# Where q and k of the fourth chunk stand in a software pipeline over graph pairs

### What does this kernel compute?

```python
h = relu(layernorm(x))                              # x: (64, 128, 512)
alpha = softmax(relu((h @ wq) @ (h @ wk).T) * (adj != 0), axis=1)
x = x + alpha @ (h @ weight)
h = relu(layernorm(x))
s = heads(h @ Wq + bq) @ heads(h @ Wk + bk).T / sqrt(32)
s = where(adj == 0, -inf, s)
x = x + (softmax(s) @ heads(h @ Wv + bv)) @ Wo + bo
```

### What was edited?

TensorE makes q and k of the fourth chunk at the end of the step before, behind the third chunk's (for the first pair, ahead of the first step), and o of the pair behind follows straight on t. ScalarE places that chunk at the end of a step as well, and takes the attention output's high parts before it copies t. VectorE takes the first layer norm's statistics for pair g+2 at the start of a step rather than behind the masks. SyncE writes and reads the rows of the norm ahead of the adjacency loads and the store. The waits for PSUM banks follow.

```diff
@@ sync, step
                     load_xT(g + 2)
+                    write_norm(g + 2)
                     load_adj(g + 2)
-                    write_norm(g + 2)
+                    read_norm(g + 2)
                 if prev:
                     store(g - 1, 1 - parity)
-                if more2:
-                    read_norm(g + 2)
@@ scalar
             place_qk(0, 2)
+            place_qk(0, 3)
 
             def step(g, prev, more, more2):
                 n = g + 1
-                if prev and more:
-                    copy_t(n, 0)
                 if prev:
                     att_hi(g - 1, 0)
                     att_hi(g - 1, 1)
+                if prev and more:
+                    copy_t(n, 0)
                 exp_scores(g, 0)
                 if prev and more:
                     copy_t(n, 1)
                 exp_scores(g, 1)
-                place_qk(g, 3)
                 exp_scores(g, 2)
...
                     place_qk(n, 2)
+                    place_qk(n, 3)
@@ vector, step
                 n = g + 1
+                if prev and more2:
+
+                    norm0_stats(n + 1, parity)
                 mask_scores(g, parity, 0)
...
                     masks(n, 1 - parity)
-                if prev and more2:
-                    norm0_stats(n + 1, parity)
@@ tensor, project_t
-                    wait(pe, probsT_ready, n, UNITS, -UNITS)
+                    wait(pe, qk_ready, n, 4, 0)
@@ tensor, project_q
+                if c == 3:
+
+                    wait(pe, probsT_ready, g, UNITS, 0)
@@ tensor, transpose_probs
-                if u == 0:
+                if u == 0 and more:
+
+                    wait(pe, tT_ready, g, 2, 3)
+                elif u == 0:
 
                     wait(pe, qk_ready, g, 4, 4)
@@ tensor, ahead of the steps
-            for c in range(3):
+            for c in range(C):
@@ tensor, step
                     project_t(n, 1)
-                if more:
-
-                    wait(pe, tT_ready, n, 2, 1)
-                project_q(g, 3)
-                project_k(g, 3)
                 if prev:
                     project_o(g - 1, 0, more)
...
                     project_k(n, 2)
+                    project_q(n, 3)
+                    project_k(n, 3)
```

### Where does the old version spend its time?

The page is one execution under the profiler, slowest core; times in us unless marked ns, Lnnn a source line. Parts: engine busy times, 40 slices in busy tenths (PEclk is TensorE's granted clock), DMA queues, the critical chain, the costliest instruction groups (busy, mean ns, idle before and its releaser), DMA issues.

```text
span 1502.1 us, 35540 instructions
## 1 busy us (share of the span) xinstructions
PE 1492.8 (99%) x13044; PEld 1331.1 (89%) x13044; DVE 1049.1 (70%) x2224; ACT 915.9 (61%) x3149; POOL 194.7 (13%) x133
## 2 busy tenths in 40 slices
PE   9999999999999999999999999999999999999998
PEld 5889888999888998889988899988899988999887
DVE  5876677666787666767667766677776678666765
ACT  4665565565665655656656656556566566565566
POOL 0101111011111111110111111111101111111100
PEclk9999999999999999999999999999999999999999
DMA  6211121112111111211112111111111211112000
GB/s 232 68 29 53 49 56 42 42 35 49 56 42 44 33 56 49 56 42 37 40 49 56 42 42 35 56 49 56 42 38 39 49 56 42 42 35 56 22 16 29
DMA packets 65349, 73.50 MB, mean 49 GB/s; under 512 B 21168, under 2 KB 37552, under 8 KB 65328
## 3 DMA queue, kind: packets, MB, share of 16 engines
q1 hardware_dynamic: 63600, 72.95, 17.1%
q10 hardware_dynamic: 1728, 0.27, 0.1%
HBM read 56.37 MB, written 16.84 MB: 49 GB/s over the span
## 4 chain that ended last, share of the span: by engine, by line
PE 94%; DVE 2%; issue 1%; DMA 1%; ACT 1%; POOL 1%; another core or an unknown queue 0%; SPq 0%; DVEq 0%; POOLq 0%; ACTq 0%
PE banks L888 33%; PE banks L899 12%; PE banks L900 11%; PE banks L901 11%; PE banks L1049 7%; PE banks L1021 4%; PE banks L1060 4%; PE banks L948 4%; PE banks L911 2%; PE banks L1106 1%; PE banks L964 1%; PE banks L966 1%; PE banks L965 1%; DMA norm_rows<-rstd 1%; DMA norm_row<-norm_rows 0%
## 5 line engine op out<-in xcount | busy, mean ns | idle before, releaser
L457 ACT ACTIVATE probs<-probs,nmax 128x128 f32<-128x128 f32 x1024 | 397.5, 397 | 60.2 <-DVE nmax L685 60.0
L680 DVE SCALAR_TENSOR_TENSOR probs<-banks,mask_add 128x512 f32<-128x512 f32 x256 | 169.5, 683 | 166.9 <-PE banks L1060 164.2
L457 ACT ACTIVATION_READ_ACCUMULATOR probs<-probs,nmax 128x1 f32 x1024 | 200.7, 196 | 0.0
L692 DVE TENSOR_TENSOR probs<-probs,rsums 128x512 f32<-128x512 f32 x256 | 177.1, 692 | 8.7
L685 DVE TENSOR_REDUCE nmax<-probs 128x4 f32<-128x512 f32 x256 | 171.0, 678 | 1.2
L464 ACT ACTIVATE probs<-banks 128x512 f32<-128x512 f32 x256 | 144.8, 593 | 31.6 <-PE banks L1049 31.5
L899 PE MATMUL banks<-hT_hi,wq_hi 128*128 128x256 f32 x512 | 149.7, 292 | 0.0
L899 PE MATMUL banks<-hT_hi,m_hi 128*128 128x256 f32 x512 | 147.0, 287 | 0.3 <-DVE m_lo L732 0.2
L1049 PE MATMUL banks<-ident,probs 128*128 128x128 f32 x1024 | 145.3, 275 | 0.6 <-DVE probs L692 0.3
L900 PE MATMUL banks<-hT_lo,wq_hi 128*128 128x256 f32 x512 | 143.5, 280 | 0.0
L901 PE MATMUL banks<-hT_hi,wq_lo 128*128 128x256 f32 x512 | 143.4, 280 | 0.0
(11 more groups left out here) (109 smaller groups left out, 3739.5 us busy)
## 6 DMA issues: line engine op xcount, KB each, us to landing
x_in_sb<-in_x SPq DMA_DIRECT2D x32, 512.0 KB, 3.4
out_x<-xs SPq DMA_DIRECT2D x31, 512.0 KB, 3.9
xT_sb<-in_xT SPq DMA_DIRECT2D x30, 512.0 KB, 3.4
norm_row<-norm_rows SPq DMA_DIRECT2D x30, 256.0 KB, 5.0
adj_sb<-in_adj SPq DMA_DIRECT2D x32, 128.0 KB, 2.2
adjT_sb<-in_adjT SPq DMA_DIRECT2D x32, 128.0 KB, 2.3
probs<-in_L_gnn_wq SPq DMA_DIRECT2D x4, 256.0 KB, 6.0
probs<-in_L_gnn_wk SPq DMA_DIRECT2D x4, 256.0 KB, 6.8
```

Source lines behind the costliest of these rows:

```text
L457: last = nc.scalar.activation(probs[:, u, j], probs[:, u, j], ACT.Exp, bias=nmax[:, u, j:j + 1], accum_out=sums[:, u, j:j + 1])
L680: nc.vector.scalar_tensor_tensor(probs[:, u], banks[:, 0:HC, i * P:(i + 1) * P], SCALE, mask_b, ALU.mult, ALU.add).then_inc(score_masked, 1)
L692: nc.vector.tensor_tensor(probs[:, u], probs[:, u], rsums[:, u].rearrange("p (h a) -> p h a", a=1).to_broadcast([P, HC, P]), ALU.mult).the ...
```

### How long did it take before?

| what | value |
|---|---|
| median of 3 runs (lowest, highest) | 1503.72 us (1502.75, 1505.39) |
| profiled execution, its own time | 1504.24 us |
| its span in the profile | 1502.1 us |
| TensorE matmul (PE) busy | 1492.8 us, 99% |
| TensorE weight load (PEld) busy | 1331.1 us, 89% |
| VectorE (DVE) busy | 1049.1 us, 70% |
| ScalarE (ACT) busy | 915.9 us, 61% |
| GpSimd (POOL) busy | 194.7 us, 13% |
| share of PE in the chain of work that ended last | 94% |
| granted TensorE clock | 1.0 |

### Faster or slower?

Slower: a run takes 4.5% more time than it did.

The changed kernel takes 1573.76 us (median of 4 runs, 1565.39 to 1576.53) against 1504.25 us before: 1.0453 times as long by the means, with a 95% interval of 1.0437 to 1.0469. The two profiled spans are 1572.8 and 1502.1 us, 70.7 us apart. From the page after: the span, the busy times, the chain that ended last by engine, and the three groups of the product t with the idle time ahead of them and what ended it. One of the four executions of the kernel with the new order alone, further down, took 2091.7 us at a mean granted clock of 0.654 and is left out of its median.

A forecast was written before the change was run, and what follows sets the result against it. TensorE was taken to bound the kernel, busy for 1492.8 of 1502.1 us. With nothing from the loop, 1503.7 + 2.8 (last step) + 1.6 (first step) = 1508.1 us, range 1504.6 to 1510.0 us.

The forecast's parts named there:

- The loop should give nothing: Loop steps: same work and order of matmul kinds, no TensorE wait to remove and no new one, so no change.
- Its first half: Loop: the work moved up on VectorE and ScalarE fills their idle time; no TensorE wait stands there to be removed.
- no new wait: Loop: TensorE gets no new wait, as o and alpha still have enough work ahead of them.
- its 5.74 us: Loop: t's 5.74 us still lie between the attention output's low parts and o, which needs them.
- its 2.80 us: Loop: t's second copy keeps the 2.80 us of o ahead of alpha.
- The last step, 2.8 us: Last step, without t: q and k no longer cover the time to the low parts; TensorE waits about 2.8 us more.
- The first step, 1.6 us: First step: moved work delays scores and VectorE's run by 2.8 us; gaps of 1.16 us absorb part, about 1.6 stay.
- the forecast direction: Whole kernel: slower; chance 0.61 of slower by over 0.2%, 0.34 within 0.2%, 0.05 faster by over 0.2%.
- The way to the other side: Earlier statistics and masks spare TensorE some 0.15 us in each of 31 steps; ends cost only 2.8 us; about 1501.9 us.

The follow-up runs named there:

- the new order alone: The changed kernel with the statistics back behind the masks and the norm rows' write and read at their old places: 1510.45 us, ratio 1.0053.

### Why was the prediction wrong?

*The cause of the measured outcome.* The loss is the write of the norm rows, 512 single numbers of 4 bytes to device memory, issued so early that its stretch of late semaphore increments falls on the end of the attention product. With this write left out of the loop and all else of the change kept, the time fell from 1573.76 to 1511.00 us; with the write kept and SyncE's old order of transfers restored, the write behind the adjacency loads, it fell to 1510.97 us. It takes both halves of the change: the same early write in the old order of TensorE and ScalarE took 1505.44 us; there it comes 2.8 us later against the scores. With ScalarE's new order added to that it took 1527.74 us. In the traces before and after, increments are late from about 5 to 9 us after its issue. After the change one of them is the attention product's: it is due 5.05 us after the write and late in 15 of 28 loop steps. In these steps TensorE stops for 1 to 6 us, in five of them ahead of the product's last matmul and in ten in the matmuls behind it, and in eight the clock is granted at half for 3.4 or 6.8 us. That the write at that place costs the time is shown; that it does so by way of the late increments is argued from these traces.

*"The loop should give nothing".* This is the step that failed. Its first half held: but for one wait of 1.78 us none was there to remove, and steps without a stop last 45.8 to 46.0 us as before. The second half, no new wait, looked at data and banks alone: o had its 5.74 us, alpha its 2.80 us, and the new order by itself indeed loses nothing in the loop (1510.45 us, mean step 45.93 against 45.98 us). It took the moved statistics for work that fills idle time and did not follow what they release: the write, 13.9 us after the scores' start before, 2.0 us ahead of them after. The loop gave 64.4 us, not 0.

*The last step, 2.8 us.* The mechanism was right: o waits for the low parts, 3.36 us in place of 0.34 us. The size was short of a term. The wait is followed by half clock for 3.4 us. The last step after on TensorE:

```profile
1538.05 1.95 PE L1067 MATMUL banks<-probs,v 128*32 128x128 f32 x64
1543.37 0.62 PE L889 MATMUL banks<-wo_hi,attT_hi 128*128 128x512 f32 x1 [3.36 <-DVE attT_lo L700]
1543.78 0.63 PE L889 MATMUL banks<-wo_lo,attT_hi 128*128 128x512 f32 x1
1544.21 0.63 PE L889 MATMUL banks<-wo_hi,attT_lo 128*128 128x512 f32 x1
```

A matmul of o starts every 0.42 us there and not every 0.23 us, which adds 3.4 / 2 = 1.7 us.

*The first step, 1.6 us.* The run of VectorE was delayed as forecast, and the transposes waited for it, 0.78 and 0.34 us after the change (2.1 us in one place with the new order alone). The second step starts 4.7 us later, of which 2.8 us are the matmuls moved into the first step; 1.9 us are left. Both ends together were put at 4.4 us; after the change they make 6.3 us, and the new order alone costs 1510.45 - 1502.32 = 8.1 us. Without the write's part the change would thus be 0.5% slower: the forecast direction was right for that part, its sum half of it. That the whole change came out slower, as forecast, is owed for the most part to the loop's 64 us, which the prediction did not have.

*The way to the other side.* It asked for short waits in TensorE's modelled ends that the early statistics would spare. With statistics early and the write late the time was 1510.97 us, with both late 1510.45 us: there were none.

*What the profile before already held.* Its only long wait of TensorE in the loop, 1.78 us at 665.36 us, ended 12.3 us after the write of that step, whose recorded increments came at 11.2 us and later: by its time the same effect, once in 30 steps.

```profile
653.07 0.46 SPq L286 DMA_DIRECT2D norm_rows<-rstd  x1
```

```profile
665.36 0.50 PE L888 MATMUL banks<-w_hi,hT_hi 128*128 128x512 f32 x1 [1.78 <-DVE xs L709]
```

The Trainium skill, "Perfetto Trace Analysis", section "DMA Instruction — HWDGE (DVE, Sync)", says that the last descriptor's increment comes only once the write is complete, and that this can take surprisingly long where the target is HBM. The trace agrees: the records of the write's packets end 1.2 us after the second transfer is issued, its first increments come at about 5.5 us and the last at about 9. The Trainium skill, "DMA: Bandwidth & Descriptors", section "Rules for kernel authors", says that a pattern with a strided last dimension becomes one descriptor for each element. The trace agrees here too: a transfer of 1 KB shows as 272 packets of 4 bytes, 16 more than it has elements.

### What carries over to other kernels?

When work moves, follow what it releases, transfers above all: a small transfer has a time of day too, and around its completions the increments that a bound engine needs can come late. Before moving a write of single elements to device memory, look in the trace at what TensorE reports while the write's increments are out, here 5 to 9 us after its issue, and leave that stretch to long products that nobody waits for. And price a long wait of TensorE with the half clock behind it: the 3.36 us for the low parts in the last step were followed by 3.4 us at half clock.

### What did the runs show of the hardware?

Two transfers of 1 KB in elements of 4 bytes were enough to make increments of TensorE late by up to 7 us, one of ScalarE by 0.75 us, and TensorE stop without a wait that the profile shows. How much it costs depends on which increment is caught. Counted as time over the 45.85 us of a step without a stop, in 28 steps, the 15 steps with a late increment of the attention product cost 64 us; with t's late increments it was 26 to 28 us, and in the old order with the load outside the stretch under 6 us, of which the kernel before has 3.6. Which part of the chip holds the increments back stays open, and so does why TensorE runs on for some microseconds behind a late increment of t, but stops 0.3 to 1.3 us behind the due time of the attention product's in most of the steps where its last matmul was on time. No run writes the same rows as one contiguous transfer, so whether the 4-byte elements matter is not shown.
